# Attention queries taken out of the per-tile steps, other rows for empty gather places, and a longer lead for the normalization

### What is the reference?

```
xt = einsum('ni,rio->rno', x, weight)                  # 8 tables of transformed nodes
out = segment_sum(xt[edge_type, src], dst)             # one gathered row an edge
x = layernorm(x + relu(out + bias))
Q, K, V = h @ Wq, h @ Wk, h @ Wv                       # h is that x
score = einsum('ehd,ehd->eh', K[src], Q[dst]) / sqrt(32) + edge_bias
attn = softmax of score over the edges of one dst
h1 = LN(h + segment_sum(attn * V[src], dst) @ Wp + bp)
out = layernorm(h + LN(h1 + gelu(h1 @ W1 + b1) @ W2 + b2))
```

### Which lines change?

1. *Empty places.* For the last block and the closing list, `unpack` adds one DVE operation: where the value is zero, the row number is `apart` (176 p + q for partition p and column q, times 128) in place of zero. `apart` is built by two operations before the last block's `unpack`.
2. *Queries.* PE's step on tile w holds only transposes and K, V. The weights of K, V stand by themselves (`wkv`), those of Q in `early`. `x1t` has a place for every tile, in `acc_w` slot w+1, so it has no ring. Q of tiles 0 to 15 follows behind tile 48 in the same phase; Q of tiles 16 to 48 stands in attention's slots 0 to 6, five a slot (three in the last) behind `take_q`, on banks 5 and 6, with ACT copying each. `take_q` of quad 7 waits for all.
3. *Lead.* `norm(m)` does the front of tile m+2 (two fronts each at m = 2 and 3), ACT's deviation is that of tile w+5. The turning of records moves from tile 28 to 30, `pens_ends` from m = 31 to 32, the flags from 32 to 33 and on.

```diff
-            def unpack(at, n):
-                c(e.tensor_scalar(rows_i[:, 0:n], ps_at[:, 0:n], -1.0, 0.0, ALU.add, ALU.max))
+            def unpack(at, n, last):
+                if last:
+                    c(e.scalar_tensor_tensor(vacant[:, 0:n], ps_at[:, 0:n], 0.0, apart[:, 0:n], ALU.is_equal, ALU.mult))
+                    c(e.scalar_tensor_tensor(rows_i[:, 0:n], ps_at[:, 0:n], -1.0, vacant[:, 0:n], ALU.add, ALU.max))
...
+                last = b == BLOCKS - 1
+                if last:
+                    c(e.tensor_scalar(apart, iota_p[:].to_broadcast([P, CC]), float(CC * P), None, ALU.mult))
+                    c(e.scalar_tensor_tensor(apart, iota_q[:, 0:CC], float(P), apart, ALU.mult, ALU.add))
...
-        NORM_LAG = 4
-        SPREAD_AT, REC_AT = 19, 28
+        NORM_LAG, LEAD = 4, 2
+        SPREAD_AT, REC_AT = 19, 30
+        FIRST_Q, LATE_QS = 16, 7
+        LATE_Q = -(-(W - FIRST_Q) // LATE_QS)
...
+            def fronts(m):
+                if m < 2:
+                    return [m]
+                return [2 * m - 2, 2 * m - 1] if m < 2 + LEAD else [m + LEAD]
...
                 for k in range(KC):
-                    ins = e.matmul(pb[:, 2 + w % 2, :], x1t[:, w % 2, k, :], wqkv[:, k, D:3 * D],
-                                   start=(k == 0), stop=(k == KC - 1))
-                ins.then_inc(s_qkv, 1)
-                if w >= 2:
-                    e.wait_ge(s_qc, w - 1)
-                for k in range(KC):
-                    ins = e.matmul(pb[:, 4 + w % 2, 0:D], x1t[:, w % 2, k, :], wqkv[:, k, 0:D],
+                    ins = e.matmul(pb[:, 2 + w % 2, :], x1t[:, w, k, :], wkv[:, k, :],
                                    start=(k == 0), stop=(k == KC - 1))
...
+        def query(e, w, bank):
+            if w >= 2:
+                e.wait_ge(s_qc, w - 1)
+            for k in range(KC):
+                ins = e.matmul(pb[:, bank, 0:D], x1t[:, w, k, :], wq[:, k, :], start=(k == 0), stop=(k == KC - 1))
+            ins.then_inc(s_qkv, 1)
+
+        def keep_query(e, w, bank):
+            e.wait_ge(s_qkv, W + w + 1)
+            e.activation(acc_w[:, w + 1, 0:D], pb[:, bank, 0:D], ACT.Copy, scale=SCALE).then_inc(s_qc, 1)
...
-            for w in range(3):
+            for w in range(3 + LEAD):
                 deviation(w)
             turned(0)
             for w in range(W):
-                if w + 3 < W:
-                    deviation(w + 3)
+                if w + 3 + LEAD < W:
+                    deviation(w + 3 + LEAD)
...
+            for w in range(FIRST_Q):
+                keep_query(e, w, 4 + w % 2)
...
+                if n == LATE_QS:
+                    e.wait_ge(s_qc, W)
                 if at_quad(n) is not None:
                     take_q(n)
+                for w in late_queries(n):
+                    query(e, w, 5 + w % 2)
```

More of the change, by code:

```diff
@@ L261, in build @@
         rows_i = cut(CC, I32)
+        apart, vacant = cut(CC), cut(CC)
+        assert cut.at <= SUM_HOTS * P + READY * P
         close_hot = walk_s[:, SUM_HOTS * P:(SUM_HOTS + READY) * P].rearrange("p (s n) -> p s n", s=READY)
@@ L278, in build @@
         cut = Cut(edge_s)
-        wqkv = cut(KC * 3 * D).rearrange("p (k n) -> p k n", k=KC)
-        x1t = cut(2 * D).rearrange("p (s k n) -> p s k n", s=2, k=KC)
+        wkv = cut(KC * 2 * D).rearrange("p (k n) -> p k n", k=KC)
+        wq = early[:, 0:KC * D].rearrange("p (k n) -> p k n", k=KC)
+        x1t = node_a[:, AW:].rearrange("p (w d) -> p w d", w=W)[:, :, 0:D].rearrange("p w (k n) -> p w k n", k=KC)
         kv_out = cut(2 * 2 * D).rearrange("p (s n) -> p s n", s=2)
@@ L1093, in collect @@
                 placed.done(e, b)
-                unpack(bass.ds(base_of(b), CC), CC).then_inc(got.sem, 1)
+                last = b == BLOCKS - 1
+                if last:
+                    c(e.tensor_scalar(apart, iota_p[:].to_broadcast([P, CC]), float(CC * P), None, ALU.mult))
+                    c(e.scalar_tensor_tensor(apart, iota_q[:, 0:CC], float(P), apart, ALU.mult, ALU.add))
+                unpack(bass.ds(base_of(b), CC), CC, last).then_inc(got.sem, 1)
             def slot(t):
@@ L1260, in mid_io @@
             got.done(e, BLOCKS - 1)
-            for n, name in enumerate(("L1_gnn_Wq", "L1_gnn_Wk", "L1_gnn_Wv")):
-                e.dma_start(wqkv[:, :, n * D:(n + 1) * D], a[name].rearrange("(k p) n -> p k n", p=P))\
-                    .then_inc(s_wq, 16)
+            for name, to in (("L1_gnn_Wq", wq), ("L1_gnn_Wk", wkv[:, :, 0:D]), ("L1_gnn_Wv", wkv[:, :, D:2 * D])):
+                e.dma_start(to, a[name].rearrange("(k p) n -> p k n", p=P)).then_inc(s_wq, 16)
             for k in range(FIRST_LOADS):
@@ L1455, in pads @@
                 e.memset(u_col, 1e6).then_inc(s_pads, 1)
+            def fronts(m):
+                if m < 2:
+                    return [m]
+                return [2 * m - 2, 2 * m - 1] if m < 2 + LEAD else [m + LEAD]
             def norm(m):
[L1458 to L1463, removed]
-                w = m - NORM_LAG
[L1465 to L1468, removed]
+                w = m - NORM_LAG
+                for k, v in enumerate(fronts(m)):
+                    if v < W:
+                        relu_add(v)
+                    if k == 0 and 0 <= w + 1 < W:
+                        root(w + 1)
+                    if 0 <= v - 1 < W:
+                        count(v - 1)
+                    if k == 0 and 0 <= w < W:
+                        normal(w)
+                    if 0 <= v - 2 < W:
+                        moment(v - 2)
                 if m == 16:
@@ L1475, in norm @@
                     walk_table()
-                if m == 31:
+                if m == 32:
                     pens_ends()
-                if 32 <= m < 44 and m % 2 == 0:
-                    k, odd = divmod((m - 32) // 2, 2)
+                if 33 <= m < 45 and m % 2 == 1:
+                    k, odd = divmod((m - 33) // 2, 2)
                     if odd:
@@ L1565, in turned @@
                 e.wait_ge(s_nt, w + 1)
-                if w >= 2:
-                    e.wait_ge(s_qkv, 2 * (w - 1))
-                e.activation(x1t[:, w % 2, :, :], pb[:, w % 2, 0:D].rearrange("p (k n) -> p k n", k=KC), ACT.Copy)\
+                e.activation(x1t[:, w, :, :], pb[:, w % 2, 0:D].rearrange("p (k n) -> p k n", k=KC), ACT.Copy)\
                     .then_inc(s_ntc, 1)
@@ L1593, in mid_scalar @@
                 e.activation(kv_out[:, w % 2, :], pb[:, 2 + w % 2, :], ACT.Copy).then_inc(s_kvc, 1)
-                e.wait_ge(s_qkv, 2 * w + 2)
-                e.activation(acc_w[:, w + 1, 0:D], pb[:, 4 + w % 2, 0:D], ACT.Copy, scale=SCALE).then_inc(s_qc, 1)
                 if 0 <= w - 1 - REC_AT < WALK_G:
                     keep_records(w - 1 - REC_AT)
+            for w in range(FIRST_Q):
+                keep_query(e, w, 4 + w % 2)
         phase(sync=first_sync, gpsimd=first_gpsimd, tensor=first_tensor, scalar=first_scalar, vector=first_vector)
@@ L1625, in at_quad, with late_queries @@
             return n if 0 <= n < QUADS else None
+        assert LATE_QS < LAG_B and LATE_QS <= CHQ + 3 and FIRST_Q >= 2 * LATE_QS
+        def late_queries(n):
+            return range(FIRST_Q + n * LATE_Q, min(FIRST_Q + (n + 1) * LATE_Q, W)) if n < LATE_QS else ()
         def x_tables(e):
@@ L1800, in x_scalar @@
                     lead_of(g)
+                for w in late_queries(n):
+                    keep_query(e, w, 5 + w % 2)
                 g = chunk_at(n, 1)
```

7 lines of the change are left out of this document (5 added, 2 removed).

### What does the profiler show before the change?

How to read it: one execution, slowest core, us unless ns; L and a number is a source line. 1 busy time by engine, 2 the same in 40 slices (tenths; PEclk the granted TensorE clock), 3 DMA queues, 4 the chain that set the end, 5 groups by cost and what they waited for, 6 DMA issues and landing times.

```text
span 5239.2 us, 87389 instructions
## 1 busy us (share of the span) xinstructions
PE 4319.5 (82%) x20011; PEld 3026.1 (58%) x20011; DVE 4574.3 (87%) x14214; ACT 2902.3 (55%) x7574; POOL 3229.3 (62%) x3370
## 2 busy tenths in 40 slices
PE   8997667677777767656988999999999999998997
PEld 4554444344444444444667777777777777776665
DVE  5888998999999989665579999999999999997666
ACT  3775555555555555200457777777677777773221
POOL 3005777777777777777267777777777777770000
PEclk9998998989888988877999999999999999999999
DMA  6443333333333333436677777777777777772000
GB/s 203 139 137 110 103 104 104 102 104 104 103 105 103 103 103 103 132 105 115 196 204 215 215 215 215 216 215 216 214 216 215 216 214 215 215 215 88 7 17 26
DMA packets 346029, 779.02 MB, mean 149 GB/s; under 512 B 75122, under 2 KB 176519, under 8 KB 345525
## 3 DMA queue, kind: packets, MB, share of 16 engines
q0 software_dynamic: 214608, 659.52, 44.1%
q1 hardware_dynamic: 127285, 111.00, 6.9%
q10 hardware_dynamic: 3632, 2.88, 0.2%
HBM read 691.52 MB, written 81.59 MB: 148 GB/s over the span
## 4 chain that ended last, share of the span: by engine, by line
PE 42%; POOL 21%; issue 14%; DVE 13%; DMA 8%; DVEq 1%; ACT 1%; SPq 0%; POOLq 0%; ACTq 0%
POOL big L749 14%; PE pb L1700 10%; PE pb L1684 8%; POOL big L1664 6%; PE pb L424 6%; DMA big<-xt_table,big 4%; PE pb L924 4%; PE pb L2108 3%; DMA big<-kv_table,walk_s 3%; PE pb L2097 2%; DVE node_a L1124 2%; DVE walk_s L1054 2%; PE pb L1535 1%; DVE big L1007 1%; PE pb L835 1%
## 5 line engine op out<-in xcount | busy, mean ns | idle before, releaser
L1664 POOL DMA_INDIRECT big<-kv_table,walk_s x1664 | 1581.1, 950 | 529.6 <-issue 466.5
L749 POOL DMA_INDIRECT big<-xt_table,big x1617 | 1571.4, 972 | 544.9 <-issue 491.0
L758 ACT ACTIVATE walk_s<-walk_s,big 128x128 f16<-128x128 f16 x3136 | 1078.2, 393 | 793.5 <-DVE walk_s L1054 788.5
L924 PE MATMUL pb<-big,walk_s 128*128 128x256 f32 x3234 | 1142.3, 451 | 432.3 <-DMA big<-xt_table,big 403.8
L1700 PE MATMUL pb<-big,early 128*128 128x264 f32 x3328 | 839.4, 396 | 102.4 <-issue 85.5
L924 PEld LDWEIGHTS pb<-big,walk_s 128*128 128x128 f32 x3234 | 596.2, 223 | 564.2 <-DMA big<-xt_table,big 530.2
L1124 DVE TENSOR_TENSOR node_a<-node_a,pb 128x256 f32 (+1 forms) x1617 | 662.6, 411 | 252.1 <-PE pb L924 236.5
L1684 PE MATMUL pb<-node_a,late 128*128 x3328 | 819.4, 390 | 4.8 <-DVE big L1821 4.5
L1700 PEld LDWEIGHTS pb<-big,early 128*128 128x128 f32 x3328 | 598.3, 191 | 226.3 <-issue 127.0
L1684 PEld LDWEIGHTS pb<-node_a,late 128*128 128x128 f32 x3328 | 606.8, 192 | 72.6 <-issue 5.9
L835 PE MATMUL pb<-walk_s 128*128 128x256 f16 x1568 | 463.9, 299 | 209.7 <-ACT walk_s L758 147.5
(11 more groups left out here) (302 smaller groups left out, 5692.1 us busy)
## 6 DMA issues: line engine op xcount, KB each, us to landing
xt_table<-big SPq DMA_DIRECT2D x98, 512.0 KB, 3.0
big<-kv_table,walk_s POOLq DMA_INDIRECT x1664, 3.7
big<-xt_table,big POOLq DMA_INDIRECT x1617
late<-pen_table SPq DMA_DIRECT2D x832, 12.1 KB
kv_table<-big SPq DMA_DIRECT2D x49, 256.0 KB, 2.5
x_store<-big SPq DMA_DIRECT2D x49, 128.0 KB, 3.2
big<-in_x POOLq DMA_DIRECT2D x48, 128.0 KB, 3.4
big<-x_store SPq DMA_DIRECT2D x6, 1024.0 KB, 10.6
```

The costliest lines, as they stand in the source:

```text
L749: e.indirect_dma_start(sum_rows[:, q % SUM_ROWS, k, :], None, xt_table, bass.IndirectOffsetOnAxis(ap=idx_all[:, i:i + 1], axis=0))\
L758: ins = e.activation(hot_v[:, t % SORT_HOTS, v, :], hot_q[:, t % SORT_HOTS, :], ACT.Copy, scale=part_c[:, t:t + 1])
L924: e.matmul(pb[:, bank, 0:D], one_hot, sum_rows[:, q % SUM_ROWS, k, :], start=True, stop=True)\
L1664: e.indirect_dma_start(rows[:, q % ROW_RING, k, 0:2 * D], None, kv_table, bass.IndirectOffsetOnAxis(ap=src_i[:, i:i + 1], axis=0))\
```

### How long did it take before?

| what | us |
|---|---|
| median of 3 runs | 5241.41 (5238.86 to 5246.03) |
| profiled execution, device time | 5240.9 |
| its span | 5239.2 |
| node tiles: first transposes to last Q | 2467.7 to 2630.2 |
| attention: first to last gather issued | 2632.5 to 4719.4 |

### What did the forecast say?

POOL's gather issue was taken to bound the two long stages and PE the node tiles between them. Terms -11.8 + 1 - 28.7 - 1.2 + 10 + 0 gave -30.7 us, so 5210.7 us, range 5198 to 5226.

### Faster or slower?

Change in run time: -0.54%.

| | before | after |
|---|---|---|
| median of 6 runs, us | 5242.15 (5238.86 to 5247.63) | 5214.19 (5210.73 to 5216.19) |
| span of the profiled execution | 5239.2 | 5210.8 |
| first transposes | 2467.7 | 2457.1 |
| last Q of the node phase ends | 2630.2 | 2604.6 |
| attention: first to last gather issued | 2632.5 to 4719.4 | 2605.3 to 4692.2 |

The changed kernel takes 0.9946 of the time before (95% interval 0.9935 to 0.9958), 28.0 us less. Forecast were 5210.7 us, 30.7 less, with a range of 5198 to 5226. Another five runs of it, beside the later experiments, had a median of 5211.25 (0.9942, 0.9929 to 0.9956).

A forecast was written before the change was run, and what follows sets the result against it.

The forecast's parts named there:

- edge, last Q to first gather: Between node tiles and attention: sixteen queries cover the last K, V store's landing and DVE's tail, -1.2 us.
- Spread rows: Last gathers before the node tiles: empty ones cost what ordinary ones do, quads 5.02 us apart, transposes earlier, -11.8 us.
- B: Rival: spread rows are no quicker than one repeated row, the 11.8 us stay, 5222 us; chance 0.08.
- D: Rival: the spread rows' regular pattern collides worse than one row, 5263 us at 10 us a quad; chance 0.03.
- The clock: Start of the node tiles: PE can begin at the half clock level, 0 to +3 us, taken as +1.
- Queries: Node tiles: 33 queries of 0.87 us each leave the phase, -28.7 us; tiles behind the closing sums take 1.93 us.
- E: Rival: PE at half clock makes attention's queries cost what they saved, POOL stops for 33 us, 5244 us; chance 0.06.
- The DMAs: Node tiles beside the record gathers: late store landings hold K, V slots, +10 us, bounds 3 and 20.
- A: Rival: the DMAs keep up in the node tiles, the 10 us do not come back, 5200.7 us; chance 0.18.
- The lead: Node tiles: two tiles more of lead hide DVE's wait for ACT's deviations, nothing; without it up to 1 us a tile.
- Attention: Attention's start: 33 queries in slots 0 to 6 do not stop POOL, 0 us, bounds 0 to +4.
- C: Rival: landings go from 2.5 to 4 us everywhere and storing binds all tiles, another 12 us, 5223; chance 0.10.

The follow-up runs named there:

- e11: Changed kernel with the empty places of one gather reading consecutive rows in place of rows 176 apart: 5214.74 us, 0.9944 of the kernel before.
- e1: Kernel before with the spread rows for empty places alone: 5231.05 us, 0.9977 of the kernel before.
- e3: Changed kernel with four slots for stored K, V tiles in place of two: 5204.44 us, 0.9922 of the kernel before.
- e8: Changed kernel with four K, V slots and the x load behind the next tile's K, V store: 5202.08 us, 0.9926 of the kernel before.
- e5: Changed kernel with LEAD = 0, fronts and deviations where they stood before: 5218.29 us, 0.9956 of the kernel before.
- e12: Changed kernel with four K, V slots, later x load and ends_table stored in 104-byte packets, its rows permuted: 5200.62 us, 0.9923 of the kernel before.
- e6: Changed kernel with all 49 queries behind the last tile, none in attention: 5239.07 us, 0.9999 of the kernel before.

### Why was the prediction right, step by step?

The span is 28.4 us shorter, 30.7 were forecast. By the prediction's own steps:

| step | forecast | measured |
|---|---|---|
| first transposes (spread rows) | -11.8 | 2457.08 - 2467.72 = -10.6 |
| node tiles: queries -28.7, clock +1, DMAs +10 | -17.7 | 147.5 - 162.5 = -15.0 |
| edge, last Q to first gather | -1.2 | 0.7 - 2.3 = -1.6 |
| attention, first to last gather | 0 | 0.0 |
| behind the last gather | not named | 518.6 - 519.8 = -1.2 |
| sum | -30.7 | -28.4 |

**Spread rows.** Right in mechanism: quads 5.0 us apart and a share of 0.37. It came 1.2 us short, which is less than the first transposes differ between the profiles of the kernels with spread rows (2455.7 to 2461.7). Rivals B and D fall with these quads, and e11 has a second pattern that is no slower.

**The clock.** The +1 did not come where it was put. The clock was 0.50 from 2420 to 2430, as forecast, but 1.00 from 2455 on, and the first transposes took 0.38 us, as at full clock; nothing was lost to it at the start. In e1, e3 and e11 they began below the full level (e1's first two tiles are 1.6 us longer than before, for the same work), so this term differs from one execution to another. The clock's cost came elsewhere, some 3.3 us in tiles 28 to 30, behind PE's idle time for the stores, where the sum had no term for it but the 10.

**Queries.** Right: tiles are 1.94 us apart behind the sums where nothing waits and 2.80 with two closing sums. E falls: PE ran the query groups at 4.48 us for five, at the full clock, but for the first (5.07).

**The DMAs.** The mis-sized term. The place (tiles 24 to 30, beside and behind the record gathers), the releaser (a slot's store) and the sign were right, and so were the bounds of 3 and 20. The value was 10 and, with the clock's +1, 11; measured were 13.7, of which 11.4 stand in these tiles. The reasoning to it was weaker than the number. It took 327 GB/s, a mean over 10 us, as what the DMAs can move; they moved 393 in 5 us here, and 408 in 5 us of the kernel before, inside that same 10 us window. The Trainium skill, HBM Reference, "Specifications (TRN2)", has some 425 GB/s for a core that streams alone, and the trace is nearer to that than to 327. But by that figure A, no loss at all, should have come true, and it did not. Mean rate was not the limit: with four slots (e3, e8) the same bytes cost 12.2 us of waits where two had 35.4. It was the spread of landings, 2.0 to 9.8 us, against a ring that forgives 3.9 us from copy to landing, some 3.3 of them behind the issue. And one transfer the prediction had only as a late landing "later", `ends_table`, moved with the lead closer to the record gathers (5.7 us behind the last one; before 10.9) and fills the DMAs with 8-byte packets. The Trainium skill, DMA: Bandwidth & Descriptors, "Why small descriptors are slow (HBM only)", says that each descriptor carries a fixed overhead beside its data; a share of 1.11 at 111 GB/s agrees in direction.

**The lead.** "I cost it at nothing" held in the sum (with the lead DVE waits 14.2 us for deviations, in place of 52.8, and PE never for DVE's normalization), but its cover was priced at up to 1 us a tile, some 30 us in all. Without it (e5) it is 5.9 us of tiles. DVE waits there in 30 places, nearly as many as before (33), but 1.25 us each in place of 1.6. The 1.1 us that the prediction gave DVE for a tile without sums leaves out the flags, 3.1 us in one tile; with two slots that did not show, with four it is a wait of PE (e12 above).

**Attention.** Zero, as forecast, on less margin than was said. The first scatter was to come 49 to 52 us behind the first gather and came at 57.2, of 60.2 allowed. Three things were left out: the steps at a chunk's end on PE stand in slots 4 to 7 (L1741 to L1774), one waits 1.9 us for ACT, and the last `take_q` ahead of the scatter ran at the half clock (3.66 us). The 3.0 us left are three queries' time; whether a few more queries stop POOL was not tried.

**C**, a dearer landing for all tiles, is half true: the median went from 2.5 to 2.8 us, not to 4, and from tile 32 on only one tile, beside the store of the penalty table, took longer than it needs (4.24 us). **Behind the last gather** 1.2 us were gained that no step has; over all kernels here that tail is 515.8 to 519.8 us long, and no edit touches it. It is within what single executions differ by.

### What carries over to other kernels?

When work is taken from a loop's bound engine, the next limit can be set by the worst transfers, not the mean ones, as here: set the ring's depth times the new pace against the maximum landing in the trace, and look at what small transfers other queues put there, and at the longest single operation of each engine that feeds the loop. Work moved off a phase in front of a paced stage must go into that stage's idle engine time, not merely to the phase's end (e6). Give unused gather places different rows; two patterns were tried, and both will do (e11).

### What did the runs show of the hardware?

- A gather whose 128 descriptors read one 1 KB row costs 6.60 us for four, at a share of 0.86 and 82 GB/s; with 128 distinct rows it is 5.0 us, paced by POOL, at 0.37 and 104 GB/s. Whether the rows stand 1 KB or 176 KB apart makes no difference.
- A store of 13 KB in 1664 packets of 8 bytes beside 256 KB stores makes POOL wait 8.5 to 9.8 us for its landing in the changed kernel and those with its lead, and 5.7 to 6.5 us in the kernel before, e1 and e5, with a DMA share of 1.1 at 111 GB/s in one 5 us window; in 104-byte packets POOL waits 5.3 us (one kernel, one profile).
- One core moved 393 GB/s for 5 us, and 408 GB/s in the kernel before.
- An indirect gather's time on POOL differs by 0.4% from one execution to another (means of 949 to 953 ns), which is 6 us over 1664 gathers.
